# The low half of the matrix M computed on POOL instead of VectorE, in a fused attention and low-rank expert kernel on one core

## Chip, cores and metric

One NeuronCore of one Trainium2 chip runs the whole kernel. The metric is device time in microseconds, the median of three runs. Engines are named as in the profile: PE is TensorE, DVE VectorE, ACT ScalarE, POOL GpSimd, SP SyncE (it issues the DMAs here).

## What is computed

For each of 16 samples, `x` is 256 channels by 2048 positions, and so is the context. The first block is linear attention over the channels, the second a mixture of eight low-rank experts on the rows of 2048.

```python
qh = einsum('bcn,oc->bon', layernorm(x), Wq)       # 8 heads of 64, softmax over the 64
kh = einsum('bcn,oc->bon', ctx, Wk)                # softmax over the 2048 positions
vh = einsum('bcn,oc->bon', ctx, Wv)
context = einsum('bhdn,bhen->bhde', kh, vh)
out = einsum('bhde,bhdn->bhen', context, qh * SCALE)
out = einsum('bcn,oc->bon', out, Wo) + bo
x = x + out / max(|out|_2 over channels, 1e-12) * g * 16
w_full = top-2 of 8 of softmax(layernorm(x) @ gate_w.T), normalised
x = x + sum over e of w_full[e] * (layernorm(x) @ lora_A[e].T @ lora_B[e].T)
```

## The kernel before

**Numbers in two halves.** Every f32 operand of a matmul is held as a high and a low f16 half. ScalarE rounds the scaled f32 to the high half; the low half is the f32 less the high half, made by VectorE, or for the queries by POOL (`q_low`). `mac3` (L866 to L869) then issues three matmuls for one product: high x high, high x low, low x high.

**The matrix M.** Since the attention is linear, keys, values, context and Wo collapse into one 512 x 256 matrix M for each sample. `out_weights` forms it in PSUM in two steps, and `m_rows` (L745) writes it to SBUF as f32, the view `mf`. ScalarE makes the high half `mm[:, HI]` (L564) and signals `m_hi`; VectorE makes the low half `mm[:, LO]` (L837) and signals `m_split`. Both are 128 partitions by 1024 elements. `o_pair` then multiplies the softmaxed queries by M; the first one waits for `m_split`.

**Turns.** `turns` (L196) runs a body on each engine 17 times: turn a computes the attention of sample a and, interleaved, the tail of the expert block of the sample before it, f. The first turn has no f and the last no a, so 15 turns have both. Each engine's order is written out by hand, and each waits only on semaphores.

**The query stage**, where the change is, works on eight pairs of 128-position tiles, s = 0 to 7. For pair s:

- TensorE: `q_pair(s)` (12 matmuls of 512 columns), and then `y_pair(s-2)` (24 matmuls of 256 columns), a part of the expert output Y of sample f. `y_pair(s)` waits from s = 2 on until `finish_y(s-2)` is done (`fin_done` at s-1), which frees its PSUM bank.
- VectorE: `q_total(s-1)` (the sums L730, their scaling L734 and the reciprocal L736), `q_subtract(s)` (maximum L720, subtraction L724), and at its end `finish_y(s-3)` (L741), which adds Y from PSUM to `x2t`. At s = 6, between `q_subtract(6)` and `finish_y(3)`, stands M's low half.
- ScalarE: `q_exponent(s)` (L461) and `q_high(s-1)` (L474); at s = 6 M's high half ahead of them.
- POOL: `q_divide(s)` (L355, waits for the reciprocal) and `q_low(s-1)` (L360, waits for the high half).
- SP: transposes the finished pair by DMA from `kx` into `kq` (L267), once `q_low` of it is done.

**The output stage** follows. TensorE runs o_pair(0), y_pair(6), o_pair(1), y_pair(7), then o_pair(2) and on; o_pair(p) from p = 3 on waits for `scale_out(p-2)` (`t_done`). For each pair ScalarE sums the squares, VectorE floors them (`floor_norm`, L756), POOL takes the power -1/2 (`inverse_norm`, L365), VectorE scales (`scale_out`, L767), and POOL adds x (`add_x`, L371). On POOL `inverse_norm(0)` stands behind `q_low(6)`, and `q_low(7)` behind that. POOL also squares the rows for the second layernorm (L341 to L348) at the start of a turn.

Of the kernel before, what the change touches and what calls it, by code (L numbers as in the profile page):

```python
# [6 lines left out]
ALU = mybir.AluOpType  # L7
# [4 lines left out]
HI, LO = 0, 1  # L12
# [51 lines left out]
def build(nc, x, xt, ctx, wqT, wkT, wvT, woT, bo, g, gateT, aT, bT, out):  # L64
# [11 lines left out]
    with es:  # L76
# [3 lines left out]
        def sem(name):  # L80
            return es.enter_context(nc.semaphore(name))
# [64 lines left out]
        mm = ct_m[:, 3072:5120].rearrange("p (h j o) -> p h j o", h=2, j=HC)  # L146
        bdf = ct_m[:, 5120:6144].bitcast(F32)
        mf = ct_m[:, 6144:8192].bitcast(F32).rearrange("p (j o) -> p j o", j=HC)
# [32 lines left out]
        m_ready, m_read, m_hi, m_split = sem("m_ready"), sem("m_read"), sem("m_hi"), sem("m_split")  # L181
# [14 lines left out]
        def turns(eng, body):  # L196

            body(Turn(None, 0), None, True)
            for i in range(B - 2):
                body(Turn(None, i + 1), Turn(None, i), True)  # L200
            body(Turn(None, B - 1), Turn(None, B - 2), False)
            body(None, Turn(None, B - 1), False)
# [119 lines left out]
        @block.gpsimd  # L322
        def _(pool):
            nc.gpsimd.memset(ident[:, :], 0.0).then_inc(consts, 1)
            nc.gpsimd.memset(ones[:, :], 1.0).then_inc(consts, 1)
            nc.gpsimd.memset(ones16[:, :], 1.0).then_inc(consts, 1)
            nc.gpsimd.memset(minus_half[:, :], -0.5).then_inc(consts, 1)
            for e in range(E_N):
                nc.gpsimd.memset(experts[:, e:e + 1], float(e)).then_inc(consts, 1)

            nc.gpsimd.memset(wg[:, :, 2 * E_N:2 * E_N + 1], S_W / N).then_inc(consts, 1)
            pool.wait_ge(consts, 13)
            nc.gpsimd.affine_select(out=ident[:, :], in_=ident[:, :], compare_op=ALU.not_equal, fill=1.0,
                                    base=0, pattern=[[-1, P]], channel_multiplier=1).then_inc(consts, 1)

            def square(f, p):

                two = x2t[:, 2 * p:2 * p + 2, :]
                if p == 0:
                    pool.wait_ge(x2_done, f.at(8, 8))  # L340
                    nc.gpsimd.tensor_tensor(sqa[:, :, :], two, two, ALU.mult).then_inc(sq_made, 1)  # L341
                else:
                    if p > 1:
                        pool.wait_ge(sq_done, f.at(7, p - 1))
                    nc.gpsimd.tensor_tensor(sqt[:, :].rearrange("p (t c) -> p t c", t=2), two, two,
                                            ALU.mult).then_inc(sq_made, 1)
                    pool.wait_ge(sq_made, f.at(8, p + 1))
                    nc.gpsimd.tensor_tensor(sqa[:, :, :], sqa[:, :, :], sqt[:, :].rearrange("p (t c) -> p t c", t=2),  # L348
                                            ALU.add).then_inc(sq_done, 1)

            def q_divide(a, s):
                pool.wait_ge(q_rcp, a.at(8, s + 1))
                e = ke[:, (s % 4) * 2:(s % 4) * 2 + 2, :].rearrange("p t (h d) -> p (t h) d", d=DH)
                r = qrcp[:, s % 4, :].unsqueeze(2).to_broadcast([P, 2 * HEADS, DH])
                nc.gpsimd.tensor_tensor(e, e, r, ALU.mult).then_inc(q_nrm, 1)  # L355

            def q_low(a, s):

                pool.wait_ge(qs_hi, a.at(8, s + 1))
                nc.gpsimd.tensor_tensor(qs[:, s % 2, :, LO, :], ke[:, (s % 4) * 2:(s % 4) * 2 + 2, :],  # L360
                                        qs[:, s % 2, :, HI, :], ALU.subtract).then_inc(qs_lo, 1)

            def inverse_norm(a, p):
                pool.wait_ge(ss_floor, a.at(8, p + 1))
                nc.gpsimd.tensor_tensor(rno[:, p % 4, :], ssf[:, p % 4, :], minus_half[:, :], ALU.pow).then_inc(r_ready, 1)  # L365

            def add_x(a, p):
                pool.wait_ge(t_done, a.at(8, p + 1))
                pool.wait_ge(xt_in[p // 2], a.at(16, 16))
                two = x2t[:, 2 * p:2 * p + 2, :]  # L370
                nc.gpsimd.tensor_tensor(two, two, ke[:, 4 + p % 2, :].rearrange("p (t c) -> p t c", t=2),  # L371
                                        ALU.add).then_inc(x2_done, 1)

            def body(a, f, more):
                if f:
                    for p in range(PAIRS):
                        square(f, p)
                if a:
                    pool.wait_ge(mv1_done, a.at(3, 3))
                    nc.gpsimd.tensor_tensor(rs1[:, :], ve1[:, :], minus_half[:, :], ALU.pow).then_inc(rs1_done, 1)  # L380
                if f:
                    pool.wait_ge(gate_step, f.at(G_STEPS, G_VAR))
                    nc.gpsimd.tensor_tensor(rs2[:, :], ve2[:, :], minus_half[:, :], ALU.pow).then_inc(rs2_done, 1)
                if a:
                    for s in range(PAIRS):
                        q_divide(a, s)
                        if s >= 1:
                            q_low(a, s - 1)
                    for p in range(PAIRS + 1):
                        if p < PAIRS:  # L390
                            inverse_norm(a, p)
                        if p == 0:
                            q_low(a, PAIRS - 1)
                        if p >= 1:
                            add_x(a, p - 1)

            turns(pool, body)

        @block.scalar
# [182 lines left out]
        def _(dve):  # L582
# [145 lines left out]
            def q_total(a, s):  # L728
                dve.wait_ge(q_exp, a.at(8, s + 1))
                nc.vector.reduce_sum(qsum[:, s % 4, :],  # L730
                                     ke[:, (s % 4) * 2:(s % 4) * 2 + 2, :].rearrange("p t (h d) -> p (t h) d", d=DH),
                                     X).then_inc(q_sum, 1)
                dve.wait_ge(q_sum, a.at(16, 2 * s + 1))
                nc.vector.tensor_scalar(qsum[:, s % 4, :], qsum[:, s % 4, :], 1.0 / S_Q, None, ALU.mult).then_inc(q_sum, 1)  # L734
                dve.wait_ge(q_sum, a.at(16, 2 * s + 2))
                nc.vector.reciprocal(qrcp[:, s % 4, :], qsum[:, s % 4, :]).then_inc(q_rcp, 1)  # L736
# [8 lines left out]
            def m_rows(a, half):  # L745
                dve.wait_ge(kr_done, a.at(2, 2))
                dve.wait_ge(m_ready, a.at(2, half + 1))
                for j in (2 * half, 2 * half + 1):

                    nc.vector.scalar_tensor_tensor(out=mf[:, j, :], in0=ps[:, M_BANK, (j % 2) * DIM:(j % 2 + 1) * DIM],  # L750
                                                   scalar=krcp[:, j:j + 1], in1=bo_b[:, :], op0=ALU.mult,
                                                   op1=ALU.add).then_inc(m_read, 1)
# [24 lines left out]
            def body(a, f, more):  # L777
# [39 lines left out]
                for s in range(2, PAIRS + 1):  # L817
                    if a and s == 3:

                        dve.wait_ge(cx_ready, a.at(1, 1))  # L820
                        nc.vector.scalar_tensor_tensor(
                            out=bdf.rearrange("p (j d) -> p j d", j=HC),
                            in0=ps[:, M_BANK, :].rearrange("p (j d) -> p j d", j=HC), scalar=1.0 / S_W,
                            in1=pairmask[:, :].unsqueeze(1).to_broadcast([P, HC, P]),
                            op0=ALU.mult, op1=ALU.mult).then_inc(bd_f, 1)
                    if a and s in (4, 5):
                        m_rows(a, s - 4)
                    if a:
                        q_total(a, s - 1)
                    if a and s == 3:  # L830
                        dve.wait_ge(bd_hi, a.at(1, 1))
                        nc.vector.tensor_tensor(bd[:, LO, :], bdf, bd[:, HI, :], ALU.subtract).then_inc(bd_split, 1)
                    if a and s < PAIRS:
                        q_subtract(a, s)
                    if a and s == 6:
                        dve.wait_ge(m_hi, a.at(1, 1))
                        nc.vector.tensor_tensor(mm[:, LO, :, :], mf, mm[:, HI, :, :], ALU.subtract).then_inc(m_split, 1)  # L837
                    if f and s >= 3:
                        finish_y(f, s - 3)
                if f and not a:  # L840
# [270 lines left out]
```

## Time and profile before

| | |
|---|---|
| Device time, median of 3 runs | 2269.0 us (2268.45 to 2269.13) |
| Time of the profiled execution | 2268.77 us |
| Its span, first to last instruction | 2267.0 us |
| Mean granted clock of TensorE | 0.985 of full speed |
| Busy: PE / DVE / ACT / POOL | 94% / 75% / 44% / 49% of the span |

The span is what the profile shows of the execution; 1.8 us of its time lie around it. Positions in the trace are microseconds from the start of the span. In a row of a timeline the square bracket at the end, where there is one, tells how long the engine was idle before the instruction and what released it. A row of groups gives the line, engine, operation, output and inputs with their shapes, the count, then busy time and mean duration. The turns repeat about every 135 us, so one turn is shown for all.

### The profile page before, as it was taken

How to read it: one execution, taken by the hardware profiler on the slowest of the kernel's cores; microseconds unless marked ns; L12 is line 12 of the kernel's file. 1: busy time of each engine (PE TensorE's matmuls, PEld its weight loads, DVE VectorE, ACT ScalarE, POOL GpSimd, SP SyncE). 2: the span in 40 equal slices, each digit the busy share in tenths (PEclk: the TensorE clock that was granted, in tenths of full speed). 3: DMA queues.
4: the chain of work that ended last, by engine and by line, in shares of the span. 5: the costliest groups of instructions: out<-in, count | busy, mean ns of one | idle time of the engine just before them, and what ended most of it. 6: DMA issues, size and time to landing. Idle time of an engine off the chain costs nothing.

```text
span 2267.0 us, 41412 instructions
## 1 busy us (share of the span) xinstructions
PE 2135.0 (94%) x17264; PEld 1473.3 (65%) x17264; DVE 1694.3 (75%) x2728; ACT 1003.7 (44%) x1393; POOL 1121.3 (49%) x802
## 2 busy tenths in 40 slices
PE   4689999999999999999999999999999999999996
PEld 1456667767576676667767576776757667666774
DVE  5677868778686877868778696877868687786862
ACT  5445344453544445353454534445353444535430
POOL 0074472636546264562636547264653627447263
PEclk8799999999999999999999999999999999999998
DMA  9357475775747567474765747468474856747450
GB/s 301 113 112 144 110 176 112 169 148 117 159 107 177 112 149 163 108 165 106 180 138 126 154 113 180 108 159 168 98 166 102 192 114 149 145 112 173 75 131 38
DMA packets 695691, 315.50 MB, mean 139 GB/s; under 512 B 668880, under 2 KB 669264, under 8 KB 687184
## 3 DMA queue, kind: packets, MB, share of 16 engines
q1 hardware_dynamic: 695504, 312.86, 61.2%
q8 instruction: 135, 2.21, 0.4%
q14 instruction: 52, 0.43, 0.1%
HBM read 111.48 MB, written 33.55 MB: 64 GB/s over the span
## 4 chain that ended last, share of the span: by engine, by line
DVE 40%; PE 40%; ACT 8%; DMA 5%; issue 4%; POOL 3%; SPq 1%; POOLq 0%; DVEq 0%; ACTq 0%
PE ps L867 10%; PE ps L868 9%; PE ps L869 9%; DVE qmx L720 6%; DVE ke L724 5%; DVE qsum L730 5%; DVE kx L585 5%; DMA kq<-kx 4%; PE ps L915 4%; PE ps L911 4%; PE ps L912 3%; DVE opnd L585 3%; ACT ke L461 3%; DVE ct_m L837 2%; ACT kx L456 1%
## 5 line engine op out<-in xcount | busy, mean ns | idle before, releaser
L355 POOL TENSOR_TENSOR ke<-ke,qrcp 128x1024 f32<-128x1024 f32 x128 | 248.4, 1941 | 450.2 <-DVE qrcp L736 450.2
L461 ACT ACTIVATE ke<-ke 128x1024 f32<-128x1024 f32 x128 | 135.3, 1057 | 465.3 <-DVE ke L724 465.3
L867 PE MATMUL ps<-kq,ct_m 128*128 128x128 f16 (+1 forms) x1536 | 313.4, 237 | 17.6 <-DMA kq<-kx 16.8
L867 PE MATMUL ps<-xh,wb 128*128 128x256 f16 x1024 | 280.2, 274 | 41.2 <-DVE x2t L741 22.1
L868 PE MATMUL ps<-kq,ct_m 128*128 128x128 f16 (+1 forms) x1536 | 313.4, 237 | 0.0
L869 PE MATMUL ps<-kq,ct_m 128*128 128x128 f16 (+1 forms) x1536 | 312.6, 237 | 0.0
L867 PE MATMUL ps<-ct_m,kq 128*128 128x256 f16 x1024 | 278.9, 272 | 2.7 <-DVE ke L767 2.6
L869 PE MATMUL ps<-xh,wb 128*128 128x256 f16 x1024 | 279.8, 273 | 0.0
L868 PE MATMUL ps<-xh,wb 128*128 128x256 f16 x1024 | 279.8, 273 | 0.0
L869 PE MATMUL ps<-ct_m,kq 128*128 128x256 f16 x1024 | 279.0, 273 | 0.0
L868 PE MATMUL ps<-ct_m,kq 128*128 128x256 f16 x1024 | 279.0, 272 | 0.0
L360 POOL TENSOR_TENSOR kx<-ke,kx 128x1024 f16<-128x1024 f32 x128 | 273.0, 2133 | 2.0 <-ACT kx L474 1.9
L622 DVE TENSOR_REDUCE kmx<-ke 128x1 f32<-128x1024 f32 x128 | 155.5, 1215 | 106.6 <-ACT ke L440 106.4
L867 PE MATMUL ps<-wq,opnd 128*128 128x512 f16 x512 | 196.9, 384 | 27.8 <-DVE ke L724 15.6
L867 PE MATMUL ps<-opnd,wk 128*128 128x512 f16 x512 | 195.4, 382 | 17.5 <-DVE opnd L585 10.8
L585 DVE SCALAR_TENSOR_TENSOR kx<-ke,kx 128x2048 f16<-128x2048 f32 x64 | 151.9, 2373 | 65.6 <-DMA kq<-kx 43.4
L485 ACT ACTIVATE junk<-ps 128x256 f16<-128x256 f32 x256 | 95.1, 376 | 234.3 <-PE ps L869 234.2
L868 PE MATMUL ps<-wq,opnd 128*128 128x512 f16 x512 | 196.4, 384 | 0.0
L869 PE MATMUL ps<-wq,opnd 128*128 128x512 f16 x512 | 196.1, 383 | 0.0
L868 PE MATMUL ps<-opnd,wk 128*128 128x512 f16 x512 | 195.4, 382 | 0.0
L869 PE MATMUL ps<-opnd,wk 128*128 128x512 f16 x512 | 195.3, 381 | 0.0
L912 PE MATMUL ps<-wa,xh 128*128 128x512 f16 x512 | 193.4, 378 | 0.0
(153 smaller groups left out, 5375.5 us busy)
## 6 DMA issues: line engine op xcount, KB each, us to landing
stage<-in_x SPq DMA_DIRECT2D x32, 1024.0 KB, 5.9
x2t<-in_xt SPq DMA_DIRECT2D x64, 512.0 KB, 4.8
out<-x2t SPq DMA_DIRECT2D x64, 512.0 KB, 5.3
stage<-in_ctx SPq DMA_DIRECT2D x30, 1024.0 KB, 6.8
wb<-in_aT SPq DMA_DIRECT2D x1, 4096.0 KB, 17.4
x2t<-in_bT SPq DMA_DIRECT2D x2, 2048.0 KB, 15.5
kq<-kx SPq DMA_TRANSPOSE x256, 4.4
stage<-in_ctx SPq DMA_DIRECT2D x3, 512.0 KB, 6.2
```

The costliest lines, as they stand in the source:

```text
L355: nc.gpsimd.tensor_tensor(e, e, r, ALU.mult).then_inc(q_nrm, 1)
L360: nc.gpsimd.tensor_tensor(qs[:, s % 2, :, LO, :], ke[:, (s % 4) * 2:(s % 4) * 2 + 2, :], qs[:, s % 2, :, HI, :], ALU.subtract).then_inc(qs ...
L461: nc.scalar.activation(two, two, ACT.Exp, scale=1.0 / (S_Z * S_W)).then_inc(q_exp, 1)
L585: return nc.vector.scalar_tensor_tensor(out=out_, in0=raw, scalar=scale, in1=high, op0=ALU.mult, op1=ALU.subtract)
L622: nc.vector.reduce_max(kmx[:, j, p % 2:p % 2 + 1], ke[:, (p % 4) * 2:(p % 4) * 2 + 2, :].rearrange("p t n -> p (t n)"), X).then_inc(kmx_do ...
L720: nc.vector.tensor_reduce(qmx[:, s % 4, :], q, X, ALU.max).then_inc(q_max, 1)
L724: nc.vector.tensor_tensor(ke[:, (s % 4) * 2:(s % 4) * 2 + 2, :].rearrange("p t (h d) -> p (t h) d", d=DH), q, qmx[:, s % 4, :].unsqueeze(2 ...
L730: nc.vector.reduce_sum(qsum[:, s % 4, :], ke[:, (s % 4) * 2:(s % 4) * 2 + 2, :].rearrange("p t (h d) -> p (t h) d", d=DH), X).then_inc(q_s ...
L867: nc.tensor.matmul(acc, l_hi, r_hi, start=first, stop=False)
L868: nc.tensor.matmul(acc, l_hi, r_lo, start=False, stop=False)
L869: return nc.tensor.matmul(acc, l_lo, r_hi, start=False, stop=last)
L912: nc.tensor.matmul(ranks, x_hi, wa[:, LO, i, :], start=False, stop=False)
```

## The change

The subtraction that makes M's low half leaves VectorE and is issued by POOL instead, with the same operands, the same wait for `m_hi` and the same signal `m_split`. On POOL it stands between `q_low(4)`, the low half of the fifth query pair, and `q_divide(6)`, the division of the seventh. Nothing else is changed.

```diff
--- before.py
+++ after.py
@@ -383,6 +383,10 @@
                     nc.gpsimd.tensor_tensor(rs2[:, :], ve2[:, :], minus_half[:, :], ALU.pow).then_inc(rs2_done, 1)
                 if a:
                     for s in range(PAIRS):
+                        if s == 6:
+                            pool.wait_ge(m_hi, a.at(1, 1))
+                            nc.gpsimd.tensor_tensor(mm[:, LO, :, :], mf, mm[:, HI, :, :],
+                                                    ALU.subtract).then_inc(m_split, 1)
                         q_divide(a, s)
                         if s >= 1:
                             q_low(a, s - 1)
@@ -832,9 +836,6 @@
                         nc.vector.tensor_tensor(bd[:, LO, :], bdf, bd[:, HI, :], ALU.subtract).then_inc(bd_split, 1)
                     if a and s < PAIRS:
                         q_subtract(a, s)
-                    if a and s == 6:
-                        dve.wait_ge(m_hi, a.at(1, 1))
-                        nc.vector.tensor_tensor(mm[:, LO, :, :], mf, mm[:, HI, :, :], ALU.subtract).then_inc(m_split, 1)
                     if f and s >= 3:
                         finish_y(f, s - 3)
                 if f and not a:
```

## Rows read from the trace of the kernel before

**Rows 1.** The page, busy us of each engine (share of the span) and instructions.

```profile
PE 2135.0 (94%) x17264; PEld 1473.3 (65%) x17264; DVE 1694.3 (75%) x2728; ACT 1003.7 (44%) x1393; POOL 1121.3 (49%) x802
```

**Rows 2.** The chain that ended last, in order of time, at 1219 us: start, us, what.

```profile
1219.39 2.82 DVE ct_m L837
```

**Rows 3.** The waits: engine line waited for: us in total, times, longest us.

```profile
PE ps L867 <- DVE x2t L741: 22.1, 15, 1.5
...
PE ps L867 <- DVE ke L767: 2.6, 1, 2.6
```

**Rows 4.** The instructions of line L837: duration min/median/max in ns, first and last start.

```profile
L837 DVE TENSOR_TENSOR ct_m<-ct_m x16: 2892/2899/2904, 141.2 to 2163.5; 128x1024 f16<-128x1024 f32 x16
```

**Rows 5.** Timeline of TensorE: start us, us, engine, line, operation [idle before <-releaser].

```profile
1218.63 0.38 PE L867 MATMUL ps<-wq,opnd 128*128 128x512 f16 x1
...
1221.01 0.38 PE L869 MATMUL ps<-wq,opnd 128*128 128x512 f16 x1
1222.87 0.28 PE L867 MATMUL ps<-xh,wb 128*128 128x256 f16 x1 [1.48 <-DVE x2t L741]
...
1225.50 0.27 PE L867 MATMUL ps<-ct_m,kq 128*128 128x256 f16 x1
...
1228.12 0.27 PE L867 MATMUL ps<-xh,wb 128*128 128x256 f16 x1
...
1238.60 0.27 PE L867 MATMUL ps<-ct_m,kq 128*128 128x256 f16 x1
```

**Rows 6.** Timeline of VectorE in the same turn, around L837.

```profile
1219.31 2.90 DVE L837 TENSOR_TENSOR ct_m<-ct_m 128x1024 f16<-128x1024 f32 x1
1222.13 0.68 DVE L741 SCALAR_TENSOR_TENSOR x2t<-ps,x2t 128x512 f32<-128x512 f32 x1
1222.73 1.20 DVE L730 TENSOR_REDUCE qsum<-ke 128x16 f32<-128x1024 f32 x1
1223.97 0.17 DVE L734 TENSOR_SCALAR qsum<-qsum 128x16 f32<-128x16 f32 x1
...
1226.69 0.68 DVE L741 SCALAR_TENSOR_TENSOR x2t<-ps,x2t 128x512 f32<-128x512 f32 x1
```

**Rows 7.** Groups by line and shape: POOL's and VectorE's; busy us, mean ns | idle before.

```profile
L360 POOL TENSOR_TENSOR kx<-ke,kx 128x1024 f16<-128x1024 f32 x128 | 273.0, 2133 | 2.0 <-ACT kx L474 1.9
...
L348 POOL TENSOR_TENSOR sqa<-sqa,sqt 128x512 f32<-128x512 f32 x112 | 171.2, 1529 | 8.8
...
L832 DVE TENSOR_TENSOR ct_m<-ct_m 128x512 f16<-128x512 f32 x16 | 10.0, 628 | 0.0
```

**Rows 8.** Timeline of POOL in the same turn, around L837.

```profile
1218.99 2.13 POOL L360 TENSOR_TENSOR kx<-ke,kx 128x1024 f16<-128x1024 f32 x1
1224.51 1.90 POOL L355 TENSOR_TENSOR ke<-ke,qrcp 128x1024 f32<-128x1024 f32 x1 [3.39 <-DVE qrcp L736]
```

**Rows 9.** Timeline of ScalarE in the same turn, around L837.

```profile
1216.86 1.04 ACT L564 ACTIVATE ct_m<-ct_m 128x1024 f16<-128x1024 f32 x1
1219.42 1.06 ACT L461 ACTIVATE ke<-ke 128x1024 f32<-128x1024 f32 x1 [1.52 <-DVE ke L724]
```

**Rows 10.** Timeline of VectorE, other places of the turn beside busy POOL, and scale_out.

```profile
1203.45 0.68 DVE L741 SCALAR_TENSOR_TENSOR x2t<-ps,x2t 128x512 f32<-128x512 f32 x1
...
1210.17 1.21 DVE L730 TENSOR_REDUCE qsum<-ke 128x16 f32<-128x1024 f32 x1
...
1230.07 1.55 DVE L756 TENSOR_SCALAR ssf<-ssq 128x2 f32<-128x2 f32 x1
...
1234.76 0.47 DVE L767 SCALAR_TENSOR_TENSOR ke<-ps,rno,g_b 128x256 f32<-128x256 f32 x1
```

**Rows 11.** Timeline of POOL at those places.

```profile
1202.86 2.13 POOL L360 TENSOR_TENSOR kx<-ke,kx 128x1024 f16<-128x1024 f32 x1
...
1208.47 2.13 POOL L360 TENSOR_TENSOR kx<-ke,kx 128x1024 f16<-128x1024 f32 x1
...
1229.69 1.90 POOL L355 TENSOR_TENSOR ke<-ke,qrcp 128x1024 f32<-128x1024 f32 x1 [1.18 <-DVE qrcp L736]
```


## The prediction

> **What bounds the kernel now.** I read the page's busy table first: TensorE is busy 94% of the span, VectorE 75%, POOL 49% [rows 1]. So a change on VectorE is worth only what it takes out of a wait of TensorE. The chain that ended last shows where to look: it runs through the vector instruction at L837, with 2.82 us [rows 2]. The waits of TensorE then give the size: 15 times it waited for the add of Y into x2t (finish_y, L741), 22.1 us in all, never over 1.5 us; a single wait of 2.6 us for scale_out (L767) belongs to the first turn [rows 3]. L837 ran 16 times, once a turn, 2.89 to 2.90 us [rows 4]. Its other steady wait, ahead of y_pair(0), lies earlier in the turn; nothing of the change is there.
>
> The turn at 1219 us, the pattern of all fifteen, in order. TensorE begins the last query projection, q_pair(7), at 1218.63, and its last matmul at 1221.01 [rows 5]. Twelve of them step by (1221.01 - 1218.63)/11 = 0.216, so y_pair(5) could start at 1221.23; it starts at 1222.87 [rows 5]. The reader is to see **1.64 us** here, not the 1.48 of the wait column, which counts from the modelled end of a matmul. y_pair(5) waits for the fourth finish_y. On VectorE that stands right behind L837: L837 at 1219.31 for 2.90, finish_y at 1222.13 for 0.68 [rows 6], and y_pair(5) starts 0.74 after the start of that finish_y. What that finish_y itself waits for, y_pair(3), was long done: TensorE had q_pair(6) and y_pair(4) behind it.
>
> Why does L837 take 2.90? The half-size copy of the same operation (L832, 512 elements) takes 0.628 [rows 7]; 512 elements more cost 0.52, the step from finish_y (512 elements, 0.68) to the sum L730 (1024, 1.20) [rows 6], so L837 is some 1.15 of work. POOL runs the subtraction q_low(4) from 1218.99 for 2.13, to 1221.12 [rows 8]. L837 ends at 1222.21; less 1.15 that is 1221.06, POOL's end. So 1.75 of its 2.90 is waiting behind POOL's instruction. The Trainium skill says the same, in "SBUF — State Buffer", section "Who interferes with whom": a VectorE instruction with two SBUF inputs shares a read interface with a GpSimd instruction that reads SBUF, and the second to issue waits out the first. By this rule, the trace agrees (1.75 us).
>
> **The change, part by part.**
>
> 1. VectorE loses L837 and its wait for m_hi. ScalarE's high half runs at 1216.86 for 1.04 [rows 9], so that wait was already met. finish_y starts at 1219.31 instead of 1222.13 and ends at 1219.99, well before 1221.23. The 1.64 us wait of y_pair(5) goes.
>
> 2. POOL gains one 128x1024 subtraction, f16 from f32 and f16, behind q_low(4). Its new wait for m_hi is met at 1217.90, three microseconds before POOL is there, so nothing queues for it. POOL issues no DMA and neither queue is passed. Start: between 1221.06 (above) and 1221.12; I take 1221.08. Duration: before has the same shape and types 128 times on POOL, q_low L360, mean 2.133 [rows 7]; I take 2.13. The lower bound is 1.90, the division of as many elements (POOL at 1224.51) [rows 8]; the upper one is twice L348, which takes 1.529 for 512 elements [rows 7], so 3.06. End 1223.21. The first reader is o_pair(0): it started at 1225.50 [rows 5] and moves by 1.64 to 1223.86 at the earliest. m_split is there 0.65 us sooner: **cost nothing**, until the subtraction takes over 2.78.
>
> 3. What M's low half meets on POOL's side: the seventh division waits for qrcp(6), today at 1224.51 [rows 8]. POOL is idle from 1221.12 to there, so 2.13 of 3.39 us fill a hole.
>
> 4. What it does to VectorE, the part that speaks against the change. With L837 gone, the sum of the seventh pair waits for its exponential, at 1219.42 for 1.06 [rows 9], so it starts at 1220.5 in place of 1222.73, **2.2 earlier**. A reduction is not held by POOL: L730 at 1210.17 took 1.21 beside a POOL subtraction that ran to 1210.60, nor is finish_y (1203.45, 0.68, beside one to 1204.99) [rows 10, 11]. The scaling behind it, L734, a TENSOR_SCALAR, comes 1.24 later [rows 6], at 1221.74, and M's low half now runs until 1223.21. Is it held? In before it never meets POOL, since POOL waits for it, and so it takes 0.17. Its nearest relative is the floor L756, also a TENSOR_SCALAR on a few f32 in SBUF: at 1230.07 it took 1.55, to 1231.62, with POOL's division running from 1229.69 for 1.90 to 1231.59 [rows 10, 11]. It was let go at 1231.45, some 0.1 before the end shown. So L734 is held to 1223.11 and ends at 1223.28; before it ended at 1224.14. The gain on VectorE shrinks from 2.2 to **0.86**. The bounds: 2.2 if it is not held, and with 3.06 on POOL it ends at 1224.21, 0.07 later than before. I take held, by the nearest row.
>
> 5. The next wait. y_pair(6) needs the fifth finish_y, L741 at 1226.69 [rows 6]; it moves to 1225.83 and releases TensorE 0.74 later, at 1226.57. TensorE arrives at 1228.12 - 1.64 = 1226.48 [rows 5]. So 0.09 is lost to a new small wait. The turn gains 1.64 - 0.09 = **1.55**.
>
> 6. Downstream. The seventh division starts just behind the reciprocal and moves 0.86 earlier; so do low half, transpose, and scale_out. The first that TensorE needs is scale_out(0), ending 1235.23, for o_pair(3) at 1238.60 [rows 5, 10]: a slack of 3.37 of which 0.7 is used. Later work of VectorE, ScalarE and POOL in the output stage and the next key stage is released by TensorE's own matmuls and moves with it, so a gain stays a gain in the next turn.
>
> 7. The first turn has no finish_y. Its wait of 2.6 before o_pair(3) [rows 3] hangs on the VectorE and POOL chain, which gains some 0.26 under the same hold (up to 2.2 without it).
>
> **Sum.** 15 x 1.55 + 0.26 = 23.5. The profiled execution took 2268.77, so 2245.3; the median of the runs is 0.2 higher, so **2245.5**. By the skill's rule ("SBUF — State Buffer", "Who interferes with whom": a tensor_scalar may take the 2-port mode and then waits for GpSimd) L734 is held as in step 4. Without any hold the sum would be 15 x 1.64 + 2.2 = 26.8, and 2242.2.
>
> **The rivals.**
>
> - **L734 is not held** (it is 16 elements, L756 is 2). For it: no row of before shows them together. Against it: L756. 2242.2.
> - **POOL's subtraction is dearer here** than L360, between 2.3 and 3.1, since its operands are other tiles. Each 0.1 over 2.13 delays L734 and finish_y and costs 0.1 a turn, 1.5 us in all: at 2.6 us 2252.6, at 3.06 (L348 doubled) 15 x 0.62 = 9.3 less than now, 2259.7. Against it: L360 has the same element counts and types.
> - **Slower**: M's low half holds L734 so long that y_pair(6) waits past its present start. Place: L734 behind POOL. Price: 15 us for each microsecond past the point. The point is at 2.13 + 1.55 = 3.7 us of POOL time, over every bound above; at 5 us it is 15 x 1.3 = 20 slower, 2289.
> - **All of VectorE is held while POOL runs.** The skill's "Perfetto Trace Analysis", section "Optimizing Scalar/DVE Operations", warns that moving work between these two engines might not help because they share a port. Taken here for every instruction, finish_y would wait for 1221.06 and end near 1221.7, and the sum for 1223.1, later than its present 1222.73, so that y_pair(6) starts 0.4 later than now: 2275. The rows of L741 and L730 beside POOL [rows 10, 11] are against it.
> - **Given back.** TensorE arrives earlier and waits longer elsewhere, for something timed by a DMA or another engine, in the next key stage: 2269 at worst. Against it: step 6.
> - That POOL would not do this work cannot be: the instruction moves with its wait and its signal.
>
> **How the numbers follow.** Held as forecast 0.72 (2243 to 2248), not held 0.09, dearer on POOL 0.12, given back 0.04, slower by either mechanism 0.03. What a measurement of this kernel can tell from no change is about 0.2%, 4.5 us. The first three are faster by more than that, as is the dearer case at its bound: 0.93. Same 0.04, slower 0.03. The range begins at the case without a hold, 2242, and reaches into the dearer case to POOL times of 2.5, which gives 2251; what is left out is its upper part, "given back" and the slower ones, with some rest below.
>
> **What would show it.** In the profile after: no vector row for M's low half and a new POOL row of about 2.13 from 1.8 behind q_sub(6); the wait of TensorE for L741 falling from 22.1 to under 3 us; one L734 in eight at 1.54 instead of 0.17; the seventh division about 0.86 earlier against TensorE's query projection; no wait of o_pair(0) for m_split. The turn is 1.5 to 1.6 shorter. The prediction is wrong if POOL's row is over 2.6, if TensorE shows a wait of over 0.3 ahead of y_pair(6) or o_pair(0), or if the wait before y_pair(0) has grown.

## The result and the profile after

The changed kernel takes **2243.2 us** in the median of 4 runs (2242.9 to 2246.3), against 2268.7 for the kernel before (4 runs; the median of the three known at the prediction was 2269.0). The ratio is 0.9892, with a 95% interval of 0.9875 to 0.9909. Its profiled execution took 2243.40 us with a span of 2241.3, so 25.4 less than that of before (2268.77); the prediction's sum said 23.5.

The page's busy table and the waits of TensorE, after. The lines of the file after L388 have moved by 4: L741 is L745, L734 is L738, L767 is L771.

```profile
span 2241.3 us, 41412 instructions
...
PE 2133.9 (95%) x17264; PEld 1473.6 (66%) x17264; DVE 1672.3 (75%) x2712; ACT 1004.8 (45%) x1393; POOL 1156.2 (52%) x818
```

```profile
PE ps L868 <- DVE xh L589: 19.1, 16, 1.4
...
PEld ps L868 <- DVE x2t L745: 2.5, 15, 0.2
PE ps L868 <- DVE ke L771: 2.3, 1, 2.3
```

The reader is to see what is missing: the 22.1 us of waits for finish_y [rows 3] are gone from TensorE's matmuls. For the weight loads (PEld), which waited 29.5 us for it before, 2.5 us are left, 15 times 0.2. VectorE is busy 22 us less (1672 for 1694), though L837 took 46.4 with it: the scaling's group grew by 21 (below, 43.2 us where it had 22.4). The first turn's wait for scale_out is 2.3, from 2.6.

The same place in a turn of the changed kernel. TensorE (start us, us): q_pair(7), y_pair(5), o_pair(0), y_pair(6).

```profile
1205.28 0.38 PE L868 MATMUL ps<-wq,opnd 128*128 128x512 f16 x1
...
1207.87 0.27 PE L868 MATMUL ps<-xh,wb 128*128 128x256 f16 x1
...
1210.49 0.27 PE L868 MATMUL ps<-ct_m,kq 128*128 128x256 f16 x1
...
1213.15 0.28 PE L868 MATMUL ps<-xh,wb 128*128 128x256 f16 x1
```

VectorE in that stretch, with finish_y(3), the seventh pair's sum, its scaling, its reciprocal and finish_y(4), and then POOL with q_low(4), M's low half and the seventh division.

```profile
1205.94 0.68 DVE L745 SCALAR_TENSOR_TENSOR x2t<-ps,x2t 128x512 f32<-128x512 f32 x1
1207.15 1.22 DVE L734 TENSOR_REDUCE qsum<-ke 128x16 f32<-128x1024 f32 x1 [0.52 <-ACT ke L465]
1208.40 1.48 DVE L738 TENSOR_SCALAR qsum<-qsum 128x16 f32<-128x16 f32 x1
1209.91 0.25 DVE L740 RECIPROCAL qrcp<-qsum 128x16 f32<-128x16 f32 x1
...
1212.42 0.68 DVE L745 SCALAR_TENSOR_TENSOR x2t<-ps,x2t 128x512 f32<-128x512 f32 x1
```

```profile
1205.62 2.14 POOL L360 TENSOR_TENSOR kx<-ke,kx 128x1024 f16<-128x1024 f32 x1
1207.72 2.13 POOL L388 TENSOR_TENSOR ct_m<-ct_m 128x1024 f16<-128x1024 f32 x1
1210.24 1.90 POOL L355 TENSOR_TENSOR ke<-ke,qrcp 128x1024 f32<-128x1024 f32 x1 [0.40 <-DVE qrcp L740]
```

Read this against [rows 5, 6, 8]. The common point, +0, is the start of the VectorE instruction right behind q_subtract(6) (1219.31 before, 1205.94 after). y_pair(5) follows q_pair(7) by 2.59, without a wait; before it was 4.24. The sum starts at +1.21, where it was at +3.42. And there is the hold that the prediction expected: the scaling L738 takes 1.48 where it took 0.17, and ends at +3.94 (predicted 3.97), while POOL's new instruction runs from +1.78 for 2.13 (predicted 1.77 and 2.13). finish_y(4) is at +6.48, predicted 6.52. y_pair(6) follows o_pair(0) by 2.66, where it was 2.62. All 16 instructions on POOL are alike, and the mean of the scaling's group, 337 ns, is that of one held in eight, (7 x 0.175 + 1.48)/8 = 0.338:

```profile
L388 POOL TENSOR_TENSOR ct_m<-ct_m x16: 2117/2130/2139, 141.7 to 2140.7; 128x1024 f16<-128x1024 f32 x16
```

```profile
L738 DVE TENSOR_SCALAR qsum<-qsum 128x16 f32<-128x16 f32 x128 | 43.2, 337 | 4.4
```

### The profile page after: what moved, and what is told of

Its sections match the earlier page's. It is cut to its first block, busy times and chain, and to the rows that moved or that the text cites. A ratio compares the mean times of both kernels' runs of the same rounds, so it can differ in the third digit from the quotient of the medians.

```text
span 2241.3 us, 41412 instructions
## 1 busy us (share of the span) xinstructions
PE 2133.9 (95%) x17264; PEld 1473.6 (66%) x17264; DVE 1672.3 (75%) x2712; ACT 1004.8 (45%) x1393; POOL 1156.2 (52%) x818
## 4 chain that ended last, share of the span: by engine, by line
PE 57%; DVE 25%; ACT 6%; DMA 4%; POOL 3%; issue 2%; SPq 2%; POOLq 0%; DVEq 0%; ACTq 0%
PE ps L868 15%; PE ps L870 15%; PE ps L869 15%; DVE kx L589 5%; DMA kq<-kx 4%; PE ps L916 4%; PE ps L912 4%; PE ps L913 3%; DVE opnd L589 3%; DVE ke L728 2%; DVE qmx L724 2%; ACT ke L465 2%; DVE qsum L734 2%; DVE stage L656 1%; ACT kx L460 1%
## 5 line engine op out<-in xcount | busy, mean ns | idle before, releaser
L868 PE MATMUL ps<-xh,wb 128*128 128x256 f16 x1024 | 280.5, 274 | 19.1 <-DVE xh L589 19.1
L360 POOL TENSOR_TENSOR kx<-ke,kx 128x1024 f16<-128x1024 f32 x128 | 272.9, 2132 | 3.1 <-ACT kx L478 3.1
L734 DVE TENSOR_REDUCE qsum<-ke 128x16 f32<-128x1024 f32 x128 | 155.6, 1215 | 55.2 <-ACT ke L465 55.2
```

What stands on the lines that cost most here:

```text
L734: nc.vector.reduce_sum(qsum[:, s % 4, :], ke[:, (s % 4) * 2:(s % 4) * 2 + 2, :].rearrange("p t (h d) -> p (t h) d", d=DH), X).then_inc(q_s ...
L868: nc.tensor.matmul(acc, l_hi, r_hi, start=first, stop=False)
```

## The experiments

Each was compared with runs of the kernel before on its own chip. These took 2267.9 us beside "changed again", the two kernels with the work on VectorE and "sum in PSUM"; 2268.7 beside the long instruction, the second short one, "behind the seventh division" and "changed, ScalarE's order"; 2268.3 beside "not in the first turn" and the last row of the table. "A turn" is the distance between the first and the last start of M's low half, divided by 15, from the instruction view of its line.

| run | us, median | ratio to before (95%) | a turn, us |
|---|---|---|---|
| before | 2268.7 | 1 | 134.82 |
| changed | 2243.2 | 0.9892 (0.9875 to 0.9909) | 133.27 |
| changed again | 2244.1 | 0.9893 (0.9878 to 0.9909) | 133.33 |
| on VectorE, behind finish_y | 2249.8 | 0.9919 (0.9905 to 0.9932) | 133.66 |
| on VectorE, behind the reciprocal | 2242.7 | 0.9889 (0.9874 to 0.9904) | 133.24 |
| changed, sum in PSUM | 2243.1 | 0.9892 (0.9877 to 0.9907) | 133.22 |
| changed, one long instruction | 2277.0 | 1.0039 (1.0024 to 1.0053) | 135.36 |
| changed, second short one | 2248.3 | 0.9907 (0.9891 to 0.9924) | 133.51 |
| changed, second short one, not in the first turn | 2245.2 | 0.9898 (0.9882 to 0.9915) | 133.39 |
| changed, one step later, behind the seventh division | 2293.7 | 1.0110 (1.0093 to 1.0126) | 136.34 |
| changed, ScalarE's order | 2223.0 | 0.9800 (0.9784 to 0.9817) | 131.88 |
| on VectorE, behind the reciprocal, with ScalarE's order | 2223.4 | 0.9799 (0.9783 to 0.9815) | 131.88 |

Turns differ a little within a run; "quiet" below is the commonest distance between two starts of y_pair(0), 134.82 us before and 133.23 in the changed kernel.

### The changed kernel again

> The changed kernel once more, beside the experiments. Its first run gained 25.4 us where the sum said 23.5; the stretch up to y_pair(0) of the second turn alone gained 1.7, of which the sum had 0.3. Theory (a): this stretch holds weight loads and differs from execution to execution, so it is chance and the stretch is at 245.4 to 247.1 us anywhere. Theory (b): the first turn really gains 1.7 us; then y_pair(0) of the second turn is again at 245.4 within 0.2. Time in both: 2243 to 2246.

2244.1 us. y_pair(0) of the second turn starts at 247.00, where the first execution of the same kernel had it at 245.40 and that of before at 247.09: theory (a), scatter of the start. In the two kernels with the work on VectorE, "sum in PSUM" and "not in the first turn" it is at 245.33 to 246.61. Part of what differs is the granted clock, which changes several times before 145 us in every one of these executions: over 30 to 145 us it was 0.79 of full speed in the first execution and 0.78 in this one. That is not all of it, since the run with the sum in PSUM also had 0.78 there and 245.52; the rest was not followed. So of the 1.7 us that the start gave between the two profiled executions, the 1.4 that the sum did not have are put down to chance.

### Is it the engine, or the place?

Two kernels leave M's low half on VectorE and change only its place. The first puts it behind finish_y:

```diff
-                    if a and s == 6:
-                        dve.wait_ge(m_hi, a.at(1, 1))
-                        nc.vector.tensor_tensor(mm[:, LO, :, :], mf, mm[:, HI, :, :], ALU.subtract).then_inc(m_split, 1)
                     if f and s >= 3:
                         finish_y(f, s - 3)
+                    if a and s == 6:
+                        dve.wait_ge(m_hi, a.at(1, 1))
+                        nc.vector.tensor_tensor(mm[:, LO, :, :], mf, mm[:, HI, :, :], ALU.subtract).then_inc(m_split, 1)
```

> M's low half stays on VectorE, only behind finish_y(3) instead of ahead of it. Theory (order): the gain comes from freeing finish_y(3) of the held instruction. y_pair(5) no longer waits (1.64 us back); M's low half starts some 0.6 later, is still held by POOL's q_low(4) and ends where it did, so what follows is 0.6 earlier than before, finish_y(4) releases y_pair(6) 0.35 late: 1.29 gained a turn, 2249.5 us (2247 to 2252), first turn unchanged. Rival (engine): the gain is that VectorE has one instruction of 1.15 to 2.9 us less in each turn; here it has it still, so the time is that of before, 2268 to 2269.

2249.8 us, the first theory's 2249.5; the rival had 2268. VectorE and TensorE of a turn of it:

```profile
1209.50 0.68 DVE L741 SCALAR_TENSOR_TENSOR x2t<-ps,x2t 128x512 f32<-128x512 f32 x1
1210.09 2.30 DVE L839 TENSOR_TENSOR ct_m<-ct_m 128x1024 f16<-128x1024 f32 x1
```

```profile
1214.04 0.27 PE L867 MATMUL ps<-ct_m,kq 128*128 128x256 f16 x1
...
1217.01 0.28 PE L867 MATMUL ps<-xh,wb 128*128 128x256 f16 x1 [0.19 <-DVE x2t L741]
```

M's low half is still held (2.30), but little waits behind it: y_pair(5) runs on time, and y_pair(6) starts 1217.01 - 1214.04 = 2.97 behind o_pair(0), 0.35 more than the undisturbed 2.62, as expected. So most of the gain, 18 us of 25, is the place. The second kernel puts the same lines, taken out at s = 6, behind the reciprocal:

```diff
                     if a:
                         q_total(a, s - 1)
+                    if a and s == 7:
+                        dve.wait_ge(m_hi, a.at(1, 1))
+                        nc.vector.tensor_tensor(mm[:, LO, :, :], mf, mm[:, HI, :, :], ALU.subtract).then_inc(m_split, 1)
```

> M's low half on VectorE, behind the reciprocal of the seventh pair, where POOL is idle. Theory (order and hold): it is not held and takes 1.15 us; POOL's seventh division, released by the reciprocal at the same moment, is held for about 1 us instead. m_split comes at about 3.9 us behind q_sub(6), before o_pair(0) needs it (4.5), and finish_y(4) is no later than in the changed kernel: 2242.5 to 2245, as good as moving the work to POOL. If POOL's division gets the interface first, M's low half takes 2.9 us, o_pair(0) waits 1.3 us a turn: 2262. Rival (engine): 2265 to 2269, since VectorE has as much to do as before.

2242.7 us: **all of the gain, with nothing moved to POOL**. VectorE and POOL:

```profile
1208.49 0.25 DVE L736 RECIPROCAL qrcp<-qsum 128x16 f32<-128x16 f32 x1
1208.66 1.16 DVE L832 TENSOR_TENSOR ct_m<-ct_m 128x1024 f16<-128x1024 f32 x1
...
1212.12 0.68 DVE L741 SCALAR_TENSOR_TENSOR x2t<-ps,x2t 128x512 f32<-128x512 f32 x1
```

```profile
1208.82 2.75 POOL L355 TENSOR_TENSOR ke<-ke,qrcp 128x1024 f32<-128x1024 f32 x1 [1.19 <-DVE qrcp L736]
```

M's low half (L832) takes 1.16, the 1.15 of work that the prediction took out of the 2.90. Now POOL pays: the division that starts 0.16 behind it takes 2.75 instead of 1.90, but no wait of TensorE grows by it. In these rows each of the two engines holds the other, and the one that started first runs through: POOL's subtraction in before (2.13, with L837 at 2.90), VectorE's here.

### Is the scaling held because it reads SBUF beside POOL?

```diff
-            def q_total(a, s):
+            def q_total(a, s, in_psum=False):
                 dve.wait_ge(q_exp, a.at(8, s + 1))
-                nc.vector.reduce_sum(qsum[:, s % 4, :],
+                total = ps[:, GATE_BANK, 480:480 + 2 * HEADS] if in_psum else qsum[:, s % 4, :]
+                nc.vector.reduce_sum(total,
...
-                nc.vector.tensor_scalar(qsum[:, s % 4, :], qsum[:, s % 4, :], 1.0 / S_Q, None, ALU.mult).then_inc(q_sum, 1)
+                nc.vector.tensor_scalar(qsum[:, s % 4, :], total, 1.0 / S_Q, None, ALU.mult).then_inc(q_sum, 1)
...
-                        q_total(a, s - 1)
+                        q_total(a, s - 1, bool(f) and s == 7)
```

> The changed kernel, where the sum of the seventh pair goes to PSUM, so that the scaling behind it reads PSUM and not SBUF (in the 15 turns with both halves). Theory (hold by the shared SBUF side): the scaling falls from 1.48 to 0.2 us beside POOL's instruction, the reciprocal is 1.3 us earlier, the seventh division starts as soon as M's low half ends, 0.4 us earlier; y_pair(6) loses its small wait of 0.04: 0.6 us in all, 2242.5. Rival (the scaling is slow for another reason, as its place behind the reduction): it stays at 1.48. Rival (the hold still costs TensorE time downstream): over 0.5 us a turn, below 2236.

2243.1 us, a turn of 133.22. VectorE, then POOL:

```profile
1206.94 1.23 DVE L735 TENSOR_REDUCE ps<-ke 128x16 f32<-128x1024 f32 x1 [0.53 <-ACT ke L465]
1208.20 0.17 DVE L739 TENSOR_SCALAR qsum<-ps 128x16 f32<-128x16 f32 x1
```

```profile
1207.51 2.13 POOL L388 TENSOR_TENSOR ct_m<-ct_m 128x1024 f16<-128x1024 f32 x1
1209.60 1.91 POOL L355 TENSOR_TENSOR ke<-ke,qrcp 128x1024 f32<-128x1024 f32 x1
```

The same instruction at the same place beside the same POOL instruction takes 0.17 as soon as its input lies in PSUM, and 1.48 with it in SBUF. The hold hangs on the SBUF input. The Trainium skill, in "SBUF — State Buffer", section "Who interferes with whom", has a pair of SBUF ports that VectorE shares with GpSimd and that a tensor_scalar can take; this trace agrees with it, by 1.48 against 0.17. The gain in time, 0.6 expected, is below what the runs can tell; the 1.3 us by which the hold lengthens VectorE's work in a turn cost the kernel next to nothing.

### The price of a longer hold

```diff
-                            nc.gpsimd.tensor_tensor(mm[:, LO, :, :], mf, mm[:, HI, :, :],
-                                                    ALU.subtract).then_inc(m_split, 1)
+                            nc.gpsimd.tensor_tensor(
+                                ct_m[:, 4096:6144].rearrange("p (r n) -> p r n", r=2),
+                                ct_m[:, 6144:8192].bitcast(F32).unsqueeze(1).to_broadcast([P, 2, 1024]),
+                                ct_m[:, 3072:4096].unsqueeze(1).to_broadcast([P, 2, 1024]),
+                                ALU.subtract).then_inc(m_split, 1)
```

> The changed kernel, where POOL's instruction for M's low half has twice the elements (the second 1024 go to a part of the tile that is dead by then, with the same values). It takes some 4.1 us. Theory (the price law of the slower rival): the held scaling of the seventh pair is let go 2 us later, finish_y(4) is 2 us later, y_pair(6) waits 1.9; 15 x 1.9 = 29 us more than the changed kernel, 2272 (2268 to 2275), slower than the kernel before by some 4 us or about equal. Rival (the hold is harmless, since o_pair(0) alone counts, which waits for m_split 1.3 us): 15 x 1.3 = 19, 2263. Rival (hidden): 2244.

2277.0 us: **slower than before**, by 0.39% (0.24 to 0.53). POOL, VectorE and TensorE of a turn:

```profile
1225.94 4.06 POOL L388 TENSOR_TENSOR ct_m<-ct_m 128x2048 f16<-128x2048 f32 x1
```

```profile
1226.62 3.41 DVE L741 TENSOR_SCALAR qsum<-qsum 128x16 f32<-128x16 f32 x1
```

```profile
1230.15 0.27 PE L871 MATMUL ps<-ct_m,kq 128*128 128x256 f16 x1 [1.29 <-POOL ct_m L388]
...
1233.31 0.28 PE L871 MATMUL ps<-xh,wb 128*128 128x256 f16 x1 [0.38 <-DVE x2t L748]
```

The instruction takes 4.06 and the scaling 3.41. TensorE waits 1.29 for m_split and another 0.38 for finish_y. Quiet turns are 1.97 longer (135.20 for 133.23), where the law of the prediction's slower rival (one microsecond of delay for one of POOL time past 2.13) gives 1.93. The time is outside the expected 2268 to 2275 all the same. Of the 5 us over 2272, 3 to 4 lie ahead of the second turn, whose y_pair(0) is at 249.84 (245.4 and 247.0 in the changed kernel): the first turn waits 0.96 for m_split and 3.06 for scale_out, where the changed kernel waited 2.26 for scale_out alone. That turn has no slack, which the expectation had left out. Behind the wait of 3.06 the granted clock also falls, to 0.77 over 155 to 160 us and 0.88 over 160 to 165; this is an estimated 5 x (0.23 + 0.12) = 1.7 us of full speed lost.

```diff
+        spare = sb("spare", [P, 1024], F16)
...
                                                     ALU.subtract).then_inc(m_split, 1)
+                            nc.gpsimd.tensor_tensor(spare[:, :].rearrange("p (j o) -> p j o", j=HC), mf,
+                                                    mm[:, HI, :, :], ALU.subtract)
```

> The changed kernel with a second POOL instruction of the same size behind M's low half, into a tile of its own that nobody reads. POOL is busy as long as in the run with the long one, but VectorE's held scaling can get in between the two. Theory (hold by a single instruction): it does, at about 2.0 us behind the start of the first, as before; the seventh division starts 1.7 us later than in the changed kernel, which the slack of o_pair(3), some 2.6 us, hides: 2243 to 2246. Rival (POOL's busy time is what counts): as with the long one, 2268 to 2275.

```profile
1212.72 1.49 DVE L741 TENSOR_SCALAR qsum<-qsum 128x16 f32<-128x16 f32 x1
```

```profile
1212.04 2.14 POOL L389 TENSOR_TENSOR ct_m<-ct_m 128x1024 f16<-128x1024 f32 x1
1214.12 2.13 POOL L391 TENSOR_TENSOR spare<-ct_m 128x1024 f16<-128x1024 f32 x1
1216.20 1.91 POOL L356 TENSOR_TENSOR ke<-ke,qrcp 128x1024 f32<-128x1024 f32 x1
```

POOL (second fence) is busy for 4.2 us behind q_low(4), as with the long instruction, but the scaling (first fence, L741) is let go after 1.49, between the two instructions. Quiet turns take 133.23 to 133.30, as in the changed kernel. So what holds VectorE is a single instruction, not POOL's busy time. The median is 2248.3 all the same, above the expected 2243 to 2246. Where are the 4 to 5 us over the changed kernel? The seventh division is 1.6 later and the first turn's wait for scale_out grew to 3.13. The next run takes the second instruction out of the first turn alone (`if f:` ahead of it).

> As the run with a second short POOL instruction, but without it in the first turn. That run took 4.6 us more than the changed kernel, though its later turns were as long as those of the changed kernel (133.28 against 133.23 us). Theory: the cost lies in the first turn, whose o_pair(3) already waits for scale_out(0), so that the seventh division's delay of 1.7 us shows in full there, and the rest is the scatter of the start. Without it in the first turn: 2243 to 2245. Rival: the second instruction costs in every turn somewhere that the turn lengths hide, or it was chance: 2248 again.

2245.2 us. So 3 of the 4 to 5 us lay in the first turn, whose o_pair(3) has no slack. The wait for scale_out there is 2.28 us again, 0.85 less. Most of the rest of the 3 us is TensorE's clock. Two stretches behind that wait, of the run with the second instruction in the first turn too, and then of this one (the third number from the end is the granted clock):

```profile
155.00:160.00 5.00, 2.33 (x17) 1.92 (x18) 2.34 (x4) 2.62 (x9) 4.34 (x4) 0.89 0.73 132
160.00:165.00 5.00, 5.00 (x35) 3.86 (x34) 3.54 (x10) 2.21 (x7) 4.79 (x6) 0.77 1.02 209
```

```profile
155.00:160.00 5.00, 3.66 (x33) 3.09 (x34) 3.29 (x9) 2.08 (x10) 4.79 (x5) 1.00 0.87 183
160.00:165.00 5.00, 5.00 (x43) 3.34 (x41) 3.68 (x10) 2.69 (x11) 4.79 (x5) 1.00 1.06 219
```

The lower clock is an estimated 5 x (0.11 + 0.23) = 1.7 us of full speed lost, and 0.85 + 1.7 is near the 2.8 by which y_pair(0) of the second turn moved (249.42 to 246.61). About one microsecond more lies in a single later turn, in both of these runs: TensorE waits 0.8 us for scale_out, and the turn is 134.2 long where the changed kernel's is 133.24. Why that turn alone has the wait was not followed.

### One step later on POOL

```diff
                     for s in range(PAIRS):
+                        q_divide(a, s)
                         if s == 6:
                             pool.wait_ge(m_hi, a.at(1, 1))
                             nc.gpsimd.tensor_tensor(mm[:, LO, :, :], mf, mm[:, HI, :, :],
                                                     ALU.subtract).then_inc(m_split, 1)
-                        q_divide(a, s)
```

> The changed kernel with M's low half one step later on POOL, behind the seventh division. Theory: nothing holds the scaling (POOL is idle), so the reciprocal is 1.3 us earlier and the division starts about 3.0 us behind q_sub(6); M's low half runs from 4.9 to 7.0 and o_pair(0), which is ready at 4.5, waits 2.4 to 2.5 us a turn: 15 x 2.45 = 37 us more than the changed kernel, 2280 (2276 to 2284), slower than before. Rival (o_pair(0) has slack, the hold was the only cost): 2242.

2293.7 us, 1.1% slower than before. The wait is the expected one (2.43 here, 2.1 to 2.4 in all sixteen turns), and the seventh pair's scaling is free at 0.18; the eighth's is held instead, 1.47, behind q_low(5). But the time is 14 us over the expected 2280, outside its range. TensorE's wait, and then stretches of two turns (us, busy of PE, PEld, DVE, ACT and POOL, then the granted clock, the share of the DMA engines and GB/s):

```profile
1237.94 0.27 PE L868 MATMUL ps<-ct_m,kq 128*128 128x256 f16 x1 [2.43 <-POOL ct_m L389]
```

```profile
279.00:284.00 5.00, 2.58 (x15) 1.65 (x13) 4.41 (x5) 2.11 (x2) 4.86 (x3) 0.77 0.66 168
284.00:289.00 5.00, 5.00 (x42) 4.25 (x41) 1.81 (x3) 1.47 (x5) 4.64 (x3) 0.88 0.81 210
...
1235.00:1240.00 5.00, 2.57 (x24) 2.08 (x23) 4.41 (x5) 2.11 (x2) 4.88 (x3) 1.00 0.73 168
1240.00:1245.00 5.00, 5.00 (x48) 4.48 (x46) 1.37 (x5) 1.51 (x5) 4.63 (x3) 1.00 0.81 210
```

In the turn at 1238 the granted clock stays at 1.00 through the wait; in the one at 282 it is 0.77 and then 0.88 over ten microseconds, where the first matmul of 256 columns took 0.37 in place of 0.27. Of the fourteen turns that have a next one, nine are 2.5 over their twins in the changed kernel (135.8 for 133.2 in a quiet one). The other five are 137.4 to 137.7 long, 1.7 longer still, 8.5 in all. They are the five with a lower clock: behind the wait each has a stretch at 0.50 of full speed, 1.2 GHz (282 to 285, 965 to 967, 1374.5 to 1377, 1647.5 to 1650 and 1920.5 to 1923 us), and the trace has no other between 250 and 2200 us. The first turn, where the clock falls too (0.86 and 0.80 over 145 to 155 us), adds 2 to 4. A wait of this length has a second price, which the expectation left out.

### The next wait of TensorE

```diff
-                    q_high(a, 0)
-                    q_exponent(a, 1)
                 if f:
                     for t in range(CC):
                         act.wait_ge(ht_ready, f.at(2, t + 1))
...
                                              ACT.Copy).then_inc(ht_hi, 1)
+                if a:
+                    q_high(a, 0)
+                    q_exponent(a, 1)
                 for s in range(2, PAIRS if a else 0):
```

> The changed kernel, and on ScalarE the two high halves for the expert output (L559) go ahead of q_high(0) and q_exponent(1), into an idle stretch. This tries whether a gain on TensorE's remaining steady wait, 1.18 us ahead of y_pair(0), survives as the first one did or is given back. Theory (TensorE's waits are the only thing between it and the end): y_pair(0) starts 1.3 us earlier, no new wait: 15 x 1.3 = 20, 2224 (2220 to 2228). Rival (given back): VectorE's chain is now as long as TensorE's, the wait returns ahead of y_pair(5) or y_pair(6): 2236 to 2244.

2223.0 us, **0.9800 of before** (0.9784 to 0.9817). TensorE's waits and ScalarE:

```profile
PE ps L869 <- DVE ct_m L590: 4.2, 15, 0.3
PE ps L869 <- DVE xh L590: 1.4, 1, 1.4
```

```profile
1165.52 1.08 ACT L557 ACTIVATE xh<-ps 128x512 f16<-128x512 f32 x2 [1.29 <-PE ps L1053]
1167.08 1.06 ACT L478 ACTIVATE kx<-ke 128x1024 f16<-128x1024 f32 x1 [0.47 <-POOL ke L355]
1168.57 1.06 ACT L465 ACTIVATE ke<-ke 128x1024 f32<-128x1024 f32 x1 [0.43 <-DVE ke L729]
```

The 19.1 us ahead of y_pair(0) are down to one wait of 1.4, in the last turn. The two high halves (L557) lie in what was idle time, and q_high(0) (L478) still starts on POOL's signal. Nothing was given back: no other wait of TensorE came in its place.

> M's low half on VectorE behind the reciprocal of the seventh pair (as in the run where it was not held), together with ScalarE's order of the last run. Theory: nothing of the gain needs POOL; the two orders add: 2242.7 less 20.4, so 2222.3 (2220 to 2225). Rival: with the wait before y_pair(0) gone, VectorE's 1.16 us more a turn bind, a wait returns: above 2227.

2223.4 us, the same turn of 131.88. The 1.16 us a turn that VectorE keeps cost nothing even here. Of the versions run, these two are the fastest.

## Why the prediction was right, by its steps

- **What bounds the kernel**: right. What came back is the 1.64 us read from the starts of the matmuls, not the 1.48 of the wait column: quiet turns shortened by 134.82 - 133.23 = 1.59, and 1.64 less the new wait of 0.04 ahead of y_pair(6) is 1.60. The wait column would have given 1.44.
- **Steps 1 and 3**: right, m_hi cost nothing and the division did not wait for POOL.
- **Step 2**: right to the hundredth, since the nearest row had the same shape and types: POOL's instruction took 2.130, against L360's 2.133. m_split was 0.64 ahead of o_pair(0), by 1209.85 and 1210.49.
- **Step 4**: right. L738 was held, 1.48 us, and was let go at +3.77 (1209.88 less 0.17), where the prediction had 3.80. That it is the hold of an SBUF operand was argued from L756; the run with the sum in PSUM shows it.
- **Step 5**: right in kind, but the new wait was put at 0.09 and measured 0.04: finish_y(4) came 0.04 sooner than estimated, mostly since the scaling was let go 0.03 sooner. Over 15 turns this is 0.7 us.
- **Step 6**: right in the turns with both halves. The seventh division moved by 0.92 against q_pair(7), where 0.86 was forecast, and the wait before y_pair(0) is 19.1 us as before, so nothing was given back.
- **Step 7**: between the two profiled executions the wait fell by 0.32, where 0.26 was forecast. This row alone does not show the gain: in the second execution of the changed kernel the first turn's waits for scale_out were 0.59 and 0.65.
- **Sum**: 15 x 1.60 + 0.3 = 24.3 is what the mechanism gives with its measured terms. Measured between y_pair(0) of the second turn and of the last (247.09 to 2240.39 before, 245.40 to 2214.20 after) the gain is 24.5. The start gave 1.7, of which the sum had 0.3, and the stretch behind the last y_pair(0) took 0.5 back, which makes the 25.7 between the two spans and the 25.4 between the two times. The medians differ by 25.5 in the first comparison and by 23.8 in the second (2267.9 and 2244.1). Of the 1.9 us by which the first gain is over the sum, some 1.2 came in the turns (0.7 by the term of step 5); the rest is what the start gave less what the end took, and is chance. The range, 2242 to 2251, held the time near its lower end.
- **The rivals**: "not held" is excluded by the row of L738, though its time, 2242.2, was nearer to the first median than the forecast; a time alone would not have told the two apart, as the run with the sum in PSUM also shows (2243.1). "Slower" has its place and its law confirmed by the long instruction (1.97 a turn for 1.93); its point, 3.7 us, was not tried closely, and 4.06 was past it. "Dearer on POOL" falls with the row of L388, 2.13. "All of VectorE is held" falls with finish_y and the sum, which took 0.68 at +0 and 1.22 at +1.21 beside POOL's subtractions.

What the prediction left unsaid is that the engine was beside the point: VectorE could keep the work, behind the reciprocal.

## What to carry to other kernels

When an instruction stands on the critical chain, first ask what is queued behind it. Moving it behind the one instruction that the bounding engine waits for brought 18 of the 25 us here, and moving it on to where POOL is idle brought all of them, as much as moving it to the other engine (2242.7 and 2243.2). When VectorE and POOL work side by side, look for instructions whose duration exceeds their twins' at other places (2.90 for 1.16, 1.48 for 0.17): in these traces they were held for the rest of a single instruction of the other engine. Here it helped to have two short instructions in place of a long one, to stand where the other engine is idle, and, for the scaling, to read from PSUM. And size a wait of TensorE by the step between the starts of its matmuls.

## What was not expected of the hardware

A wait of TensorE of 2.4 us, in the kernel with M's low half behind the division, was followed in five of fourteen turns by a lower granted clock, in one of them 0.77 and 0.88 over ten microseconds, that is, partly at 1.2 GHz and partly at 2.4, and this cost another 1.7 us. The same came in the first turn behind waits of 3.06 us (long instruction), 3.13 (second short one) and 2.1 (behind the division), but not behind the 2.58 of before or the 2.26 of the changed kernel (1.00 over 145 to 165 us). Waits of 1.2 to 1.5 us in before, the changed kernel and the long instruction left it at 1.00 over 165 to 2150 us. Why only some of the waits of 2.1 to 2.6 us are followed by it stays open.

That a scaling of 16 elements per partition is held as long as a large instruction would be (1.48 and, beside the long one, 3.41 us, for 0.17 of work) was predicted. That the waiting engine gets in between two POOL instructions issued back to back was only seen in passing in before, where the floor L756 was let go between the division and the low half behind it (1.55); the run with the second short instruction shows it (1.49).
